# Moving a row-group sum from VectorE to TensorE, and the fold of sixteen code tiles into an earlier stage, in a two-layer graph kernel

### What does this kernel compute?

```python
def _gat_layer(h, adj_mask, W_l, lw, lb, a):
    Wh = h @ W_l
    u = Wh @ lw[:C] @ a
    v = Wh @ lw[C:] @ a
    e = leaky_relu(u + v.T + lb @ a, negative_slope=0.2)
    att = softmax(where(adj_mask, e, -9e15), axis=1)
    return elu(att @ Wh)

h = relu(layernorm(x)); h0 = h; outs = [h]
for i in range(2):
    h = 0.2 * h0 + 0.8 * _gat_layer(h, adj > 0, W[i], lin_w[i], lin_b[i], attn[i])
    outs.append(h)
x = x + concatenate(outs, -1) @ mlp_w + mlp_b
h = relu(layernorm(x))
a = (adj == 1)
x = x + concatenate([a @ h / a.sum(1), h], 1) @ weight + bias
```

### What does the change do?

- `join`: TensorE adds the five parts of a group of the first layer, in 64 columns each, as five f32 products with the identity matrix into bank 7: two between the second and the third unit of the next group's second tile, three between the third and the fourth.
- VectorE adds the five parts of the one remaining column (the weight sums), makes the rows for those without a neighbour and the reciprocals in that tile, and adds TensorE's sum and those rows after the first off mask of the third tile (`take_joined`). The transposes of codes in that tile move behind its first unit.
- The fold of the mean's first sixteen tiles (`premix`) is made during the second layer's first sixteen tiles, from the same loaded codes, and kept in 32 KB that the first layer used. The mean no longer loads these sixteen.
- The additions `base(5)`, `base(6)` and `base(7)` in the mean move to a later place.

```diff
+                def premix(n):
+                    if n == 0:
+                        dve.wait_ge(coded, 2 * NT)
+                    m32 = w32(pt[(NT + n) % NP])
+                    nc.vector.scalar_tensor_tensor(w32(eqs[n]), m32, 1, m32, ALU.logical_shift_right, ALU.bitwise_xor).then_inc(mixed, 1)
...
-                def add_pairs(e):
+                def weight_sums(e):
                     dve.wait_ge(on_out[0], IT * (e + 1))
                     dve.wait_ge(off_out[0], IT * (e + 1))
                     ec.sync()
+                    nc.vector.tensor_reduce(ln[:, 4, :], part5[:, :, :, C], AX.X, ALU.add).then_inc(red, 1)
+                    dve.wait_ge(red, e + 1)
+                    ec.mark(nc.vector.tensor_scalar(nonb[:, :], ln[:, 4, :], 0.0, None, ALU.is_equal))
+
+                def lonely_rows(e):
                     if e == 0:
                         dve.wait_ge(w_on, NCH)
-                    ec.mark(nc.vector.tensor_tensor(av[:, :, :], part5[:, :, 0, :], part5[:, :, 1, :], ALU.add))
-                    ec.mark(nc.vector.tensor_tensor(bb[:, :, :], part5[:, :, 3, :], part5[:, :, 4, :], ALU.add))
-
-                def add_third(e):
+                    dve.wait_ge(mw_r, 1)
                     ec.sync()
-                    nc.vector.tensor_tensor(av[:, :, :], av[:, :, :], part5[:, :, 2, :], ALU.add).then_inc(red, 1)
+                    ec.mark(nc.vector.tensor_tensor(ln[:, 4, :], ln[:, 4, :], nonb[:, :], ALU.add))
+                    ec.mark(nc.vector.tensor_tensor(bb[:, :, 0:C], meanw[:, 0:C].unsqueeze(1).to_broadcast([P, IT, C]), wide(nonb[:, :]), ALU.mult))
+                    ec.sync()
+                    ec.mark(nc.vector.reciprocal(rd[:, :], ln[:, 4, :]))
+
+                def take_joined(e):
+                    dve.wait_ge(joined, e + 1)
+                    ec.sync()
+                    nc.vector.tensor_tensor(av[:, :, 0:C], tpb[:, :].rearrange("p (t c) -> p t c", c=C), bb[:, :, 0:C], ALU.add).then_inc(mn_r, 1)
...
                     off_mask(0, n, 0)
+                    if g > 0 and r == 2:
+                        take_joined(g - 1)
...
                     off_mask(0, n, 1)
                     if g > 0 and r == 1:
-                        add_pairs(g - 1)
-                    if g > 0 and r == 2:
-                        lonely_add(g - 1)
+                        weight_sums(g - 1)
...
                     if g > 0 and r == 1:
-                        add_third(g - 1)
-                    if g > 0 and r == 2:
-                        denominators(g - 1)
+                        lonely_rows(g - 1)
...
-                    if g > 0 and r == 1:
-                        lonely_add(g - 1)
...
-                    if g > 0 and r == 1:
-                        lonely(g - 1)
...
-                    if g > 0 and r == 1:
-                        lonely_mean(g - 1)
...
+                    if n < NX:
+                        premix(n)
...
+                    if i < NX:
+                        g, c = MORDER[i]
+                        src = eqs[g * NCH + c]
+                        dve.wait_ge(mixed, g * NCH + c + 1)
+                    else:
+                        src = xb[i % 2]
+                        dve.wait_ge(mixed, i + 1)
+                    nc.vector.tensor_scalar(w32(onb[V % NS]), w32(src), word(BITS[q]), None, ALU.bitwise_and).then_inc(eq, 1)
...
+                def join(e, js):
+                    if js[0] == 0:
+                        pe.wait_ge(on_out[0], IT * (e + 1))
+                        pe.wait_ge(off_out[0], IT * (e + 1))
+                    for j in js:
+                        last = nc.tensor.matmul(tpb[:, :], identf[:, :], part5[:, :, j, 0:C], start=(j == 0), stop=(j == 4))
+                    if js[-1] == 4:
+                        last.then_inc(joined, 1)
+                        b7.append((mn_r, e + 1))
...
-                    if n + 2 < NT:
+                    if n + 2 < NT and not (g > 0 and r == 2):
                         transpose_codes(n + 2)
                     unit(0, n, 0)
+                    if n + 2 < NT and g > 0 and r == 2:
+                        transpose_codes(n + 2)
                     unit(0, n, 1)
-                    if n == 1 or (g > 0 and r >= 5) or (g > 1 and r == 0):
+                    if n == 1 or (g > 0 and (r == 1 or r >= 5)) or (g > 1 and r == 0):
                         pe.wait_ge(p_in, min(n + 3, NT))
                         claim_b7()
...
+                    elif g > 0 and r == 1:
+                        join(g - 1, (0, 1))
+                        unit(0, n, 2)
+                        join(g - 1, (2, 3, 4))
+                        unit(0, n, 3)
```

More of the change, by code:

```diff
@@ L54 @@
 KB = 1024
+NX = 16
 def word(bits):
@@ L163, in gnn_program @@
         xb = [packed, at(4 * KB, 2 * KB, U8)]
+        eqs = [at(16 * KB + 2 * i * KB, 2 * KB, U8) for i in range(NX)]
         part5 = parts[:, :].rearrange("p (t j c) -> p t j c", j=5, c=CE)
@@ L247, in gnn_program @@
         red, ech, mn_r, ex_r = sem("sums_added"), sem("row_chain"), sem("exp_arg"), sem("exp_done")
+        joined = sem("sums_joined")
         clip, at_r = sem("exp_arg_clipped"), sem("rows_divided")
@@ L300, in _ @@
                             sp.wait_ge(c_st[i], 16 * len(range(i, NT, NP)))
+                    if NP <= n < NP + NX:
+                        sp.wait_ge(mixed, n - NP + 1)
                     sp.dma_start(pt[M % NP], codes_d[n]).then_inc(c_in[M % NP], 16)
-                for i in range(NT):
+                for i in range(NX, NT):
                     g, c = MORDER[i]
-                    M = 2 * NT + i
-                    if i < NP:
+                    M = 2 * NT + i - NX
+                    if i < NX + NP:
                         sp.wait_ge(off_r, 4 * (M - NP) + 4)
@@ L516, in scaled_sums @@
                         act.wait_ge(red, e)
+                        act.wait_ge(joined, e)
                     for it in range(IT):
@@ L1041, in sums_out @@
                         dve.wait_ge(red, NG - 1)
+                        dve.wait_ge(joined, NG - 1)
                     for i in range(4):
@@ L1074, in lonely_add @@
                     ec.sync()
-                    if E < NG - 1:
-                        dve.wait_ge(red, E + 1)
                     ec.mark(nc.vector.tensor_tensor(av[:, :, :], av[:, :, :], bb[:, :, :], ALU.add))
@@ L1080, in denominators @@
                     ec.sync()
[L1081 to L1085, removed]
+                    ec.mark(nc.vector.reciprocal(rd[:, :], av[:, :, C]))
                 def attend(E):
@@ L1516, in mix @@
                 def mix(i):
-                    M = 2 * NT + i
+                    M = 2 * NT + i - NX
                     dve.wait_ge(c_in[M % NP], 16 * (M // NP + 1 - len(range(M % NP, NT, NP))))
-                    if i >= 2:
+                    if i >= NX + 2:
                         dve.wait_ge(eq, 4 * (i - 2) + 4)
@@ L1531, in pick @@
                         dve.wait_ge(off_r, V - NS + 1)
-                    dve.wait_ge(mixed, i + 1)
-                    nc.vector.tensor_scalar(w32(onb[V % NS]), w32(xb[i % 2]), word(BITS[q]), None, ALU.bitwise_and).then_inc(eq, 1)
+                    if i < NX:
[6 more added lines that the diff above has]
+                    nc.vector.tensor_scalar(w32(onb[V % NS]), w32(src), word(BITS[q]), None, ALU.bitwise_and).then_inc(eq, 1)
                 def pick_half(s):
                     i, q = s // 2, 2 * (s % 2)
-                    if s == 0:
-                        mix(0)
                     pick(i, q)
                     pick(i, q + 1)
-                    if q == 2 and i + 1 < NT:
+                    if q == 2 and NX <= i + 1 < NT:
                         mix(i + 1)
@@ L1558, in _ @@
                 variances(6)
-                base(5)
                 scaled_y(5)
@@ L1577, in _ @@
                 pick_half(8)
-                base(6)
                 scaled_y(6)
@@ L1600, in _ @@
                 pick_half(18)
-                base(7)
                 scaled_y(7)
@@ L1606, in _ @@
                     pick_half(s)
+                    if s > 20:
+                        base(s - 16)
                 def mean_sums(g):
```

### What does the profiler show before the change?

How to read it: one execution, slowest core, us unless ns; L and a number is a source line. 1 busy time by engine, 2 the same in 40 slices (tenths; PEclk the granted TensorE clock), 3 DMA queues, 4 the chain that set the end, 5 groups by cost and what they waited for, 6 DMA issues and landing times. The chain is left out here.

```text
span 1730.8 us, 50283 instructions
## 1 busy us (share of the span) xinstructions
PE 1537.5 (89%) x21783; PEld 1494.5 (86%) x21783; DVE 1523.1 (88%) x2462; ACT 1300.9 (75%) x1488; POOL 83.5 (5%) x118
## 2 busy tenths in 40 slices
PE   2377888888888889888699999999999999799999
PEld 2377888788888888787699999999999999799999
DVE  8899999999999999999798787869688788876665
ACT  4777899989899898989699999999999994200000
POOL 1100000101010000101100000000000000000000
PEclk9689999999999999999899999999999999999999
DMA  8988999999999999997211112112121111233331
GB/s 276 353 310 311 388 379 401 363 409 374 410 371 408 383 382 405 365 410 273 62 45 44 56 45 63 45 56 62 39 63 50 57 51 33 62 111 88 87 94 45
DMA packets 114701, 356.02 MB, mean 206 GB/s; under 512 B 8976, under 2 KB 17200, under 8 KB 114480
## 3 DMA queue, kind: packets, MB, share of 16 engines
q1 hardware_dynamic: 91040, 304.27, 46.4%
q0 software_dynamic: 8960, 29.43, 6.0%
q10 hardware_dynamic: 14480, 19.11, 3.0%
HBM read 325.45 MB, written 27.33 MB: 204 GB/s over the span
## 5 line engine op out<-in xcount | busy, mean ns | idle before, releaser
L500 ACT ACTIVATE region<-ub,bigv 128x1024 uint8<-128x1024 f32 x1024 | 1096.1, 1149 | 28.5 <-PE bank L1726 11.3
L1720 PE MATMUL bank<-wsplit,region 128*128 128x195 bf16 x8192 | 789.3, 250 | 41.5 <-DVE region L971 35.7
L1720 PEld LDWEIGHTS bank<-wsplit,region 128*128 128x128 fp8e3 x8192 | 695.9, 99 | 52.5 <-DVE region L971 34.6
L1726 PE MATMUL bank<-wsplit,region 128*128 128x130 f16 x8192 | 558.5, 221 | 51.5 <-DVE region L981 50.1
L1726 PEld LDWEIGHTS bank<-wsplit,region 128*128 128x128 fp8e3 x8192 | 501.6, 98 | 76.3 <-DVE region L981 71.3
L981 DVE SCALAR_TENSOR_TENSOR region<-region 128x512 uint32<-128x512 uint32 x512 | 340.0, 684 | 9.4 <-PE bank L1726 8.6
L971 DVE SCALAR_TENSOR_TENSOR region<-region 128x512 uint32<-128x512 uint32 x512 | 335.5, 684 | 10.1 <-ACT region L500 9.9
L993 DVE TENSOR_SCALAR region<-region 128x4096 uint8<-128x4096 int32 x128 | 292.6, 2286 | 0.3 <-DMA region<-in_adj 0.3
L1947 PE MATMUL bank<-wsplit,region 128*128 128x129 f16 x4032 | 239.5, 222 | 8.9 <-DVE region L1533 8.9
L1947 PEld LDWEIGHTS bank<-wsplit,region 128*128 128x128 fp8e3 x4032 | 237.5, 99 | 10.2 <-DVE region L1533 10.0
L1533 DVE TENSOR_SCALAR region<-region 128x512 uint32<-128x512 uint32 x256 | 101.0, 424 | 45.5 <-PE bank L1947 40.3
(11 more groups left out here) (234 smaller groups left out, 691.2 us busy)
## 6 DMA issues: line engine op xcount, KB each, us to landing
region<-in_adj SPq DMA_DIRECT2D x128, 2048.0 KB, 11.0
region<-codes_d SPq DMA_DIRECT2D x128, 256.0 KB, 2.6
codes_d<-region ACTq DMA_DIRECT2D x64, 256.0 KB, 6.5
ub<-u_d POOLq DMA_DIRECT2D x16, 512.0 KB, 7.5
hg<-h_d POOLq DMA_DIRECT2D x16, 256.0 KB, 6.2
stg<-m_d POOLq DMA_DIRECT2D x16, 256.0 KB, 4.9
region<-in_x SPq DMA_DIRECT2D x4, 512.0 KB, 6.8
h_d<-wsplit POOLq DMA_DIRECT2D x4, 512.0 KB, 4.4
```

The lines of the kernel that those rows point to most:

```text
L500: last = nc.scalar.activation(sv[:, b, :], ub[G % 2][:, :], ACT.Relu, bias=bigv[l][:, t:t + 1], scale=BIG)
L1720: return nc.tensor.matmul(acc_on[it], columns(onb[U % NS], it, b), wsplit[:, c * TC + 2 * q + b, 0:WC], start=(c == 0 and q == 0 and b == ...
L1726: return nc.tensor.matmul(acc_off[it], columns(offb[U % NO], it, b), woff[:, c * TC + 2 * q + b, WO:WO + WF], start=(c == 0 and q == 0 and ...
```

### How fast was the old version?

| | before |
|---|---|
| time, median of 3 (range) | 1733.3 us (1732.35 to 1733.87) |
| profiled execution, its time / its span | 1732.64 us / 1730.8 us |
| PE (TensorE) busy | 1537.5 us, 89% |
| DVE (VectorE) busy | 1523.1 us, 88% |
| ACT (ScalarE) busy | 1300.9 us, 75% |
| mean granted TensorE clock | 0.972 |

### What happened to the run time?

Change in run time: -0.24%.

| | before | after |
|---|---|---|
| time, median of 17 runs each (range) | 1732.35 us (1731.36 to 1735.06) | 1728.84 us (1724.84 to 1732.19) |
| ratio, 95% interval | | 0.9976 (0.997 to 0.9983) |
| profiled execution, span | 1730.8 us | 1728.6 us |
| PE busy | 1537.5 us | 1557.8 us |
| DVE busy | 1523.1 us | 1509.0 us |

The ratio is worth about 4 us. VectorE lost 14 us of work and TensorE gained 20 us. The digits of the profile's page for the first layer look as before; VectorE's two new waits in that layer show in its list of waits. Engine, line waited for: us in total, times, longest, from 60 to 815 us, first before and then after.

What follows compares the result with a forecast made beforehand. The prediction took VectorE to bound the first layer and the final stage's start, and TensorE the second layer. With 1 us off the first layer, 5 us off the mean and none lost in the second, it forecast 1727 us, range 1715 to 1740.

Steps and rivals of the forecast that it cites:

- What VectorE saves: First layer, bound by VectorE: about 3.8 us removed and 1.9 us added per group, saving 1.9 us, 13 us in all.
- That VectorE would wait for TensorE's sum: First layer's join: sum ready at 11.4 us, VectorE there at 9.4 us, so it waits about 2 us per group.
- its terms 4.7, 2.3 and 4.3: TensorE's second unit ends 4.7 us after the first addition, next unit 2.3 us, f32 products 4.3 us.
- the 1 us it kept for the layer: First layer: the saving is nearly eaten by the wait for TensorE's sum, so 1 us is kept.
- What the f32 products cost: First layer's join on TensorE: five f32 products cost 3.5 us at least, estimated 4.3 us per group.
- the rival to the slow side: First layer: f32 products take 7.5 us per group, VectorE waits 3 us longer in seven groups, 1748 us; slower 0.22.
- That the moved folds cost nothing in the second layer: Second layer: TensorE is full and VectorE is not, so the moved mixes cost nothing.
- The mean: Final stage, VectorE bound at its start: some four mixes of about 0.6 us and a base addition leave, 5 us off.

Runs made afterwards that it cites:

- the run whose wait for the sum was gone: The whole change with VectorE's addition of TensorE's sum moved behind the next conversion, against the kernel before: 1720.51 us, ratio 0.9936.

### Why the prediction came out

The forecast was 1727 us (1715 to 1740), with 1 us from the first layer, 5 us from the mean and nothing lost in the second layer. The kernel went from 1732.35 to 1728.84 us, ratio 0.9976 (0.997 to 0.9983). The main cause of that gain is the early fold of sixteen of the mean's tiles: alone, with the later base additions and the sixteen loads left out that belong to it, it made the kernel 3.3 us faster (ratio 0.9981, 0.9972 to 0.999). The join on TensorE alone made no difference that the runs resolve (0.9993, 0.9984 to 1.0001), because the 13 us that VectorE saved went to its waits for TensorE's sum and for the adjacency loads (8.4 and 4.7 us in the whole change).

**What VectorE saves: right.** The forecast had VectorE holding the first layer (its digits are nines to the nineteenth slice; the forecast said the eighteenth) and saving 1.9 us per group, 13 us in all. With both waits taken away (the sum added after the next conversion, the adjacency loads cut to three quarters, which leaves out a quarter of the matrix) the last conversion of the first layer started 11.5 us sooner, with 2.4 us of small waits left on VectorE, and the kernel took 1716.99 us, ratio 0.9909 (0.9894 to 0.9925).

**That VectorE would wait for TensorE's sum: right in kind, too long in size.** The forecast took the time of readiness from one group, 11.4 us after the point where VectorE's first addition stood (its terms 4.7, 2.3 and 4.3 make 11.3), against 9.4 us for VectorE, and gave each of seven groups a wait of 2 us, 14 us in all. That is more than the 13 us saved, so the 1 us it kept for the layer does not come out of its terms. The trace shows this very wait in that group, the fifth, and a much shorter one in the fourth:

```profile
500.44 0.69 DVE L1057 TENSOR_TENSOR av<-bank,bb 128x512 f32<-128x512 f32 x1 [2.02 <-PE bank L1737]
```

```profile
405.21 0.69 DVE L1057 TENSOR_TENSOR av<-bank,bb 128x512 f32<-128x512 f32 x1 [0.41 <-PE bank L1737]
```

Over the seven groups it was 8.4 us: about 2.0 us in three of them, 1.0 in one and 0.4 in three. The group that the forecast read was one of the long ones. In other executions the seven waits made 11.5 us together (the join alone) and 10.0 us (the change with the loads cut to three quarters). Why TensorE lags more in some groups was not looked into.

**What the f32 products cost: right.** The estimate was 4.3 us per group, and the rival to the slow side had 7.5; the trace shows 4.5 us, ten instructions of 512 columns for five products. The Trainium skill, "FP8 and Floating Point Precision", TensorE Precision Notes, says that a true FP32 product goes through the array in four passes. The trace agrees: a product of 512 columns took 0.89 us, and four passes at 0.41 ns per column, which is what lies between this kernel's units of 195 and 130 columns (1.51 and 1.08 us for sixteen products), would take 0.85 us, an estimate with that page's count.

**The adjacency loads: missing.** The sum had no term for them, since before the change VectorE waited 0.3 us for them in the whole layer. With the join they cost it 4.7 us, and 8.2 us in the run whose wait for the sum was gone. That the first layer's forecast of 1 us still came out near the measured zero is luck, an offset of two misses: 14 us of one wait were forecast, and 8.4 us of it with 4.4 us of another came.

**That the moved folds cost nothing in the second layer: wrong.** TensorE is full in most of that layer, and VectorE has slack on average, but not at the layer's start, where the folds were put: before, it was busy for 19.59 of the 20 us from 875 to 895 us. There TensorE waits for VectorE's masks, and with the fold alone the last such wait ended at 932.5 us, against 926.6 us before; from there on TensorE is full and the lag stays. With the fold alone the layer took 1.2 us more (621.1 against 619.9 us). How much of that each fold costs was not taken apart.

**The mean: right in kind, its size uncertain.** 5 us were forecast; with the fold alone the mean took 5.2 us less than in the profiled execution before (261.5 against 266.8 us), where VectorE had been busy for 24.18 of its first 25.50 us. But about 1.5 us of this was the clock: before, TensorE was granted 0.50 (1.2 GHz) from 1507.5 to 1510.5 us, and 96 of its products took 7.31 us; with the join alone, whose mean is the same program, it was granted 1.00 (2.4 GHz) through the same products, they took 5.75 us, and the mean took 265.2 us. Against that one the fold saves 3.7 us.

So the 13 us went to two waits, and most of it was to be had: with the addition moved behind the next conversion, which takes 2.2 us, the kernel took 1720.51 us, ratio to before 0.9936 (0.9923 to 0.9948).

### What carries over to other kernels?

When work moves from a full engine to one with slack, write down when the other engine will have it ready, in that engine's own order with its lag, and place the first use after that moment; here 2.2 us of other work put in between were worth 7 to 8 us. A resource for which nobody waits is not shown to be free: before counting a saving, see how much faster it can go, here the loads, whose engines were busy all along. An engine that has slack on average may have none where a stage starts. And before a few us of a stage are put down to a change, read that stage in a second execution of the same program: here about 1.5 of 5.2 us were the granted clock.

### What did the runs show that was not expected?

The DMA engines' share in the first layer is 1.01 before and after, at 390 GB/s, and yet nothing waited for them before (0.3 us). The share showed no idle time, and the wait came when VectorE could have gone 1.5% faster (11.5 of 775.5 us). A load took 11.0 us in the median to land before and 11.7 us after, and 7.6 us at three quarters of its size. The landing time alone does not tell the wait either: it was 11.3 us with the fold alone, where VectorE waited 0.2 us, and 11.4 us with the join alone, where it waited 4.0 us. Stretch 200 to 780 us, before and in the whole change with three-quarter loads; the last three columns are the granted clock, the DMA share and GB/s:

```profile
200.00:780.00 580.00, 510.24 (x6863) 481.44 (x6861) 579.50 (x676) 530.49 (x657) 23.00 (x20) 0.98 1.01 390
```

```profile
200.00:780.00 580.00, 529.50 (x6948) 492.90 (x6946) 569.97 (x670) 532.67 (x662) 22.97 (x20) 0.99 0.83 303
```

The Trainium skill, "HBM Reference", Specifications (TRN2), says that a core streaming alone measures about 425 GB/s, bounded by its 16 DMA engines, and that about 358 GB/s is its share when both cores of the pair stream. This case agrees that a core alone gets more than the share: one core runs, the layer moves 390 GB/s in the mean, and the slices of the profile's page reach 411 after.

The kernels with the join and whole loads also scatter most: 7.4 us between the fastest and the slowest run of the change, 6.1 with the join alone, 6.7 with the later addition, against 3.7 before, 1.6 with the fold alone and 1.1 and 2.8 with shorter loads. The two with shorter loads have four runs each, so their ranges tell little. In the change the short runs are those with the higher granted clock: 0.974 to 0.978 in the six shortest (1724.84 to 1726.55 us), 0.971 to 0.973 in the six longest (1729.96 to 1732.19 us). In 21 runs of the kernel before the clock varied as much (0.972 to 0.979) without that. Whether the clock, the loads or both make the scatter is not shown.
